# Self-attention of a decoder block: x split by token tile, projections placed elsewhere in a head group, and the transposed scores masked by a GpSimd select

### What is the reference?

```python
q, k, v = (proj(Wq), proj(Wk), proj(Wv))          # 16 heads of 32
q = q * cos + _rotate_half(q) * sin
k = k * cos + _rotate_half(k) * sin
att = jnp.einsum('bhqd,bhkd->bhqk', q, k) / math.sqrt(hd)
mask = jnp.triu(jnp.full((T, T), -jnp.inf, dtype=att.dtype), k=1)
att = jax.nn.softmax(att + mask, axis=-1)
out = jnp.einsum('bhqk,bhkd->bhqd', att, v)
out = out.transpose(0, 2, 1, 3).reshape(B, T, D)
return out @ Wo.T
```

### What does the change do?

- Mask: the matmul that adds the mask to the transposed scores goes. After each exponential, a GpSimd `affine_select` puts zeros in the diagonal 128 x 128 block in place, and the products with v wait for it.
- Projections: 5 matmuls after each of the 8 score steps, 4 ahead of the turned maxima and 4 behind them, none between transposed scores. Each tile of 12 matmuls waits for its own PSUM bank and, in the last head group, for its own tile of x.
- x: batches 1 to 3 are split in four token tiles, two in the third head group and two in the fourth.
- Start: x and the weights arrive by chunk of the inner dimension, staged in `rows`, and the first projection goes chunk by chunk. The output weights are split at the end of the first group, and `rows` is loaded after that.
- The copy of v moves from ScalarE to VectorE, and the loop over batches 1 and 2 is written out.

```diff
...
+        staged = rows[:, :, :].rearrange("p t d -> p (t d)")
+        assert DC * HG * GW + HG * D == NT * D
+
+        def w_places(c):
+            return staged[:, c * HG * GW:(c + 1) * HG * GW], wqkv[:, 0, c, :], wqkv[:, 1, c, :]
+
+        def wo_places():
+            return staged[:, DC * HG * GW:], *(wo[:, part, :, :].rearrange("p g n -> p (g n)") for part in range(2))
+
+        def x_places(b, i):
+
+            if b == 0:
+                return x_raw[:, i, :], x_sp[:, 0, i, :], x_sp[:, 1, i, :]
+            some = slice(i * P, (i + 1) * P)
+            return x_raw[:, :, some], x_sp[:, 0, :, some], x_sp[:, 1, :, some]
...
-        def groups(body, finish):
-
-
-            def run(eng):
+        def groups(body):
+            for b in range(B):
                 for hg in range(HG):
-                    body(0, hg, hg == 0, False)
-                with eng.Fori(1, B - 1) as b:
-                    for hg in range(HG):
-                        body(b, hg, False, False)
-                for hg in range(HG):
-                    body(B - 1, hg, False, hg == HG - 1)
-                finish()
-            return run
+                    body(b, hg, b == 0 and hg == 0, b == B - 1 and hg == HG - 1)
...
-                sp.dma_start(x_raw[:, :, :], xT[0]).then_inc(x_in, 16)
-                for n in range(W_LOADS):
-                    if n == DC:
-                        sp.wait_ge(w_lo, 3)
-                    elif n >= 3:
-                        sp.wait_ge(w_lo, n - 2)
-                    slot, place, _, _ = weight_load(n)
-                    sp.dma_start(place, wqkvT[:, n, :] if n < DC else woT).then_inc(w_in[slot], 16)
-                    if n == 2:
-                        sp.dma_start(cos_t[:, :, :], rope[0]).then_inc(tables_in, 16)
-                        sp.dma_start(sin_t[:, :, :], rope[1]).then_inc(tables_in, 16)
-                sp.dma_start(rows[:, :, :], x).then_inc(rows_in, 16)
-                with sp.Fori(1, B) as b:
-                    sp.wait_ge(x_lo, b)
+                for c in range(DC):
+                    sp.dma_start(x_raw[:, c, :], xT[0, :, c, :]).then_inc(chunk_in[c], 16)
+                    sp.dma_start(w_places(c)[0], wqkvT[:, c, :]).then_inc(chunk_in[c], 16)
+                sp.dma_start(cos_t[:, :, :], rope[0]).then_inc(tables_in, 16)
+                sp.dma_start(sin_t[:, :, :], rope[1]).then_inc(tables_in, 16)
+                sp.dma_start(wo_places()[0], woT).then_inc(wo_in, 16)
+                for b in range(1, B):
+                    sp.wait_ge(x_lo, b * TT)
                     sp.dma_start(x_raw[:, :, :], xT[b]).then_inc(x_in, 16)
+                    if b == 1:
+                        sp.wait_ge(w_lo, DC + 1)
+                        sp.dma_start(rows[:, :, :], x).then_inc(rows_in, 16)
...
-                nc.gpsimd.affine_select(out=mask_kq[:, :], in_=mask_kq[:, :], compare_op=ALU.is_ge, fill=MASKED,
-                                        base=0, pattern=[[1, P]], channel_multiplier=-1).then_inc(const_pool, 1)
-
-                def lo_x(b):
-                    pool.wait_ge(x_hi, b + 1)
-                    nc.gpsimd.tensor_tensor(x_sp[:, 1, :, :], x_raw[:, :, :], x_sp[:, 0, :, :].bitcast(F32),
-                                            ALU.subtract).then_inc(x_lo, 1)
+
+                def lo_x(b, i):
+                    pool.wait_ge(x_hi, b * TT + i + 1)
+                    src, hi, lo = x_places(b, i)
+                    nc.gpsimd.tensor_tensor(lo, src, hi.bitcast(F32), ALU.subtract).then_inc(x_lo, 1)
...
+                def hide_later(g, kc):
+                    for h in range(GH):
+                        block_of = p_t[:, h, p_at[kc]:p_at[kc] + P]
+                        pool.wait_ge(exped, g * GH * TT + kc * GH + h + 1)
+                        nc.gpsimd.affine_select(out=block_of, in_=block_of, compare_op=ALU.is_ge, fill=0.0, base=0,
+                                                pattern=[[1, P]], channel_multiplier=-1).then_inc(hidden, 1)
+
                 def group(b, hg, first, last):
                     g = b * HG + hg
+                    if hg == HG - 1 and not last:
+                        lo_x(b + 1, 2)
+                        lo_x(b + 1, 3)
                     if not first:
                         lo_out(g - 1, (hg - 1) % HG)
-                    if not last:
-                        lo_q(g + 1)
-                    if hg == HG - 2 and not (isinstance(b, int) and b == B - 1):
-                        lo_x(b + 1)
-
-                lo_x(0)
+                    if hg == HG - 2 and b < B - 1:
+                        lo_x(b + 1, 0)
+                        lo_x(b + 1, 1)
+                    for kc in range(TT):
+                        hide_later(g, kc)
+                        if kc == TT - 2 and not last:
+                            lo_q(g + 1)
...
-                def split_x(b):
-                    act.wait_ge(x_in, b * 16 + 16)
-                    act.wait_ge(projected, b * (HG * TT))
-                    nc.scalar.activation(x_sp[:, 0, :, :], x_raw[:, :, :], ACT.Copy).then_inc(x_hi, 1)
-
-                def keep_v(g, par):
-                    act.wait_ge(projected, g * TT + TT)
-                    if not isinstance(g, int) or g >= 2:
-                        act.wait_ge(summed, g - 1)
-                    nc.scalar.activation(v[:, par, :, :], proj_ps[:, :, QK:GW], ACT.Copy).then_inc(v_copied, 1)
+                def hi_x(b, i):
+                    if b >= 1:
+                        act.wait_ge(x_in, b * 16)
+                        act.wait_ge(projected, (b * HG - 1) * TT + i + 1)
+                    src, hi, _ = x_places(b, i)
+                    nc.scalar.activation(hi, src, ACT.Copy).then_inc(x_hi, 1)
+
+                def hi_wo():
+                    src, hi, _ = wo_places()
+                    act.wait_ge(wo_in, 16)
+                    nc.scalar.activation(hi, src, ACT.Copy).then_inc(w_hi, 1)
...
+                    if hg == HG - 1 and not last:
+                        hi_x(b + 1, 2)
+                        hi_x(b + 1, 3)
                     if not first:
                         hi_out(g - 1, (hg - 1) % HG)
+                    if hg == HG - 2 and b < B - 1:
+                        hi_x(b + 1, 0)
+                        hi_x(b + 1, 1)
...
-                            if n == 1 and not last:
-                                keep_v(g + 1, (hg + 1) % 2)
                             if n == 2 * GH + 1 and not last:
                                 hi_q(g + 1)
-                    if hg == HG - 2 and not (isinstance(b, int) and b == B - 1):
-                        split_x(b + 1)
-
-                split_x(0)
-                for n in range(W_LOADS):
-                    slot, place, hi, _ = weight_load(n)
-                    act.wait_ge(w_in[slot], 16 * (n // 3 + 1))
-                    nc.scalar.activation(hi, place, ACT.Copy).then_inc(w_hi, 1)
-                keep_v(0, 0)
+                    if g == 0:
+                        hi_wo()
+
+                for c in range(DC):
+                    act.wait_ge(chunk_in[c], 32)
+                    hi_x(0, c)
+                    src, hi, _ = w_places(c)
+                    nc.scalar.activation(hi, src, ACT.Copy).then_inc(w_hi, 1)
                 hi_q(0)
-                act.wait_ge(w_lo, W_LOADS)
-                groups(group, lambda: hi_out(NG - 1, HG - 1))(act)
+                groups(group)
+                hi_out(NG - 1, HG - 1)
...
-                for n in range(W_LOADS):
+                def lo_w(n, places):
                     dve.wait_ge(w_hi, n + 1)
-                    _, place, hi, lo = weight_load(n)
-                    nc.vector.tensor_tensor(lo, place, hi.bitcast(F32), ALU.subtract).then_inc(w_lo, 1)
+                    src, hi, lo = places
+                    nc.vector.tensor_tensor(lo, src, hi.bitcast(F32), ALU.subtract).then_inc(w_lo, 1)
+
+                for c in range(DC):
+                    dve.wait_ge(x_hi, c + 1)
+                    src, hi, lo = x_places(0, c)
+                    nc.vector.tensor_tensor(lo, src, hi.bitcast(F32), ALU.subtract).then_inc(x_lo, 1)
+                    lo_w(c, w_places(c))
 
                 def rotate(g):
                     dve.wait_ge(projected, g * TT + TT)
-                    dve.wait_ge(v_copied, g + 1)
...
+                    if g >= 2:
+                        dve.wait_ge(summed, g - 1)
+                    nc.vector.tensor_copy(v[:, g % 2, :, :], proj_ps[:, :, QK:GW]).then_inc(v_copied, 1)
...
+                    dve.wait_ge(rows_in, 16)
...
+                    if g == 0:
+                        lo_w(DC, wo_places())
...
+                by_column = [(tt, c, n) for c in range(DC) for tt in range(TT) for n in range(3)]
 
                 def project(g, hg, start, stop):
 
-                    for tt, c, n in products[start:stop]:
+                    for tt, c, n in (products if g >= 1 else by_column)[start:stop]:
+                        if g == 0 and tt == 0 and n == 0:
```

(85 more changed lines are left out.)

### Where does the old version spend its time?

One profiled execution on the slowest core, in us unless ns is written; L12 is line 12 of the kernel. 1 busy time (PEld: TensorE's weight loads), 2 busy tenths in 40 slices (PEclk: granted clock), 3 DMA queues, 4 the chain that ended last, 5 costly groups with the idle time before them and its releaser, 6 DMA issues. The chain is left out here.

```text
span 1601.3 us, 25465 instructions
## 1 busy us (share of the span) xinstructions
PE 1405.1 (88%) x9093; PEld 1166.7 (73%) x9093; DVE 1009.1 (63%) x1681; ACT 656.5 (41%) x1037; POOL 258.8 (16%) x229
## 2 busy tenths in 40 slices
PE   2898998899899858999999974699999999998990
PEld 2665666666666437888888863599999999997770
DVE  4665555566556456564646356677777777775677
ACT  3334243234423424332424133466656566564222
POOL 1001002000100011010100000222222222221662
PEclk9999999999999878999999997599999999999995
DMA  6000000000000024030313030467878778784654
GB/s 275 1 1 27 1 1 27 2 1 1 1 1 1 1 79 147 20 120 27 124 42 103 1 113 33 171 237 283 290 274 282 291 273 279 278 283 163 186 173 142
DMA packets 61597, 190.41 MB, mean 119 GB/s; under 512 B 7112, under 2 KB 7116, under 8 KB 60624
## 3 DMA queue, kind: packets, MB, share of 16 engines
q1 hardware_dynamic: 48880, 147.93, 25.4%
q0 software_dynamic: 12640, 41.43, 8.8%
HBM read 156.30 MB, written 33.03 MB: 118 GB/s over the span
## 5 line engine op out<-in xcount | busy, mean ns | idle before, releaser
L415 PE MATMUL proj_ps<-wqkv,x_sp 128*128 128x384 f32 x768 | 174.2, 362 | 26.4 <-DVE wo L297 26.4
L1510 DVE TENSOR_TENSOR e_w_sp<-e_w_raw,e_w_sp 128x1024 fp32r<-128x1024 f32 x141 | 169.0, 1222 | 20.4 <-ACT e_w_sp L1468 13.9
L967 PE MATMUL c_score_ps<-ct,x_t 128*128 128x402 f32 x768 | 159.3, 360 | 0.0
L1454 POOL DMA_INDIRECT e_x_g<-x_rows,e_index x94 | 103.2, 1097 | 322.5 <-DVE e_index L1521 307.9
L1468 ACT ACTIVATE e_w_sp<-e_w_raw 128x1024 fp32r<-128x1024 f32 x141 | 146.0, 1059 | 19.9 <-DMA e_w_raw<-w_experts 19.6
L415 PEld LDWEIGHTS proj_ps<-wqkv,x_sp 128*128 128x128 f32 x768 | 134.9, 199 | 26.3 <-issue 26.3
L986 PE MATMUL c_out_ps<-cr,weigh_t 128*128 128x512 f32 (+1 forms) x624 | 147.3, 394 | 1.4 <-DVE weigh_t L826 1.4
L967 PEld LDWEIGHTS c_score_ps<-ct,x_t 128*128 128x128 f32 x768 | 140.9, 194 | 7.1 <-issue 5.3
L1569 PEld LDWEIGHTS e_gate_ps<-e_x_t,e_w_sp 128*128 128x128 f32 x1128 | 140.5, 191 | 5.9 <-DVE e_x_t L1531 1.8
L371 DVE TENSOR_REDUCE row_max<-score_ps 128x1 f32<-128x128 f32 (+3 forms) x256 | 114.3, 483 | 47.7 <-PE score_ps L448 46.0
L1569 PE MATMUL e_gate_ps<-e_x_t,e_w_sp 128*128 128x256 f32 x1128 | 142.1, 282 | 1.4 <-DVE e_x_t L1531 1.4
(11 more groups left out here) (207 smaller groups left out, 2229.1 us busy)
## 6 DMA issues: line engine op xcount, KB each, us to landing
e_w_raw<-w_experts SPq DMA_DIRECT2D x141, 512.0 KB, 5.8
y_rows<-e_y SPq DMA_DIRECT2D x47, 512.0 KB, 2.8
raw<-ctxT SPq DMA_DIRECT2D x16, 800.5 KB, 4.3
raw<-ctx_rows SPq DMA_DIRECT2D x16, 768.0 KB, 4.7
x_raw<-xT SPq DMA_DIRECT2D x4, 1024.0 KB, 5.0
rows<-x_rows SPq DMA_DIRECT2D x1, 4096.0 KB, 14.1
x_rows<-rows SPq DMA_DIRECT2D x4, 1024.0 KB, 6.1
out<-rows SPq DMA_DIRECT2D x4, 1024.0 KB, 5.2
```

What stands on the lines that cost most here:

```text
L415: mm = nc.tensor.matmul(proj_ps[:, tt, 0:GW], x_sp[:, xs, c, tt * P:(tt + 1) * P], wqkv[:, ws, c, hg * GW:(hg + 1) * GW], start=(c == 0 an ...
L967: mm = nc.tensor.matmul(score_ps[:, f, 0:MQ], x1_t[:, xs, c, qt * P:(qt + 1) * P], ct[:, cs, c, f * MQ:(f + 1) * MQ], start=False, stop=(c ...
L1454: nc.gpsimd.indirect_dma_start(x_g[:, par, half, :], None, x2_rows, bass.IndirectOffsetOnAxis(ap=index[:, par, half:half + 1], axis=0)).th ...
L1510: nc.vector.tensor_tensor(w_sp[:, par, part, 1, :], w_raw[:, par, part, :], w_sp[:, par, part, 0, :].bitcast(F32), ALU.subtract).then_inc( ...
```

### How fast was the old version?

| what | value |
|---|---|
| time, median of 3 runs | 1604.87 us (1603.40 to 1604.93) |
| time of the profiled execution | 1603.19 us |
| span of that execution | 1601.3 us |
| TensorE matmul, busy | 1405.1 us (88%) |
| VectorE, busy | 1009.1 us (63%) |
| ScalarE, busy | 656.5 us (41%) |
| GpSimd, busy | 258.8 us (16%) |
| granted TensorE clock, mean | 0.941 of full speed |

### What did the forecast say?

TensorE was taken to bound the head groups, loading and splitting the start. Gains of 16 - 3 + 16 + 11 + 9 + 2 = 51 us, none hidden, led to 1555 us, range 1536 to 1578.

### Did it help?

The edit saved 3.0% of the run time.

| kernel | time, median | runs | against before |
|---|---|---|---|
| before | 1604.13 us (1599.71 to 1604.93) | 4 | |
| changed | 1554.62 us (1553.10 to 1557.65) | 4 | 0.9699, 95% interval 0.9676 to 0.9723 |

The account below looks back on a forecast made before the run.

Parts of the forecast that it names:

- Start: Start of the kernel: the first projection ends near 20.5 us instead of 36.5, 16 us won.
- Output weights' split behind the first group: Between groups 0 and 1: splitting the output weights there, by ScalarE and VectorE, gives back about 3 us.
- Split of x by token tile: Three waits for the split of x, 8.6 us, vanish, as does ScalarE's long copy there: 9 us won.
- Written-out loop: Loop over batches 1 and 2: writing it out may bring 2 us more.
- Projections put into two idle stretches of each group: In 15 groups, projections fill idle stretches of 0.60 and 0.85 us: 1.1 us each won, about 16 us.
- Mask swap: Each group: mask matmuls cost TensorE about 1.6 us, waits charged at 0.9 us; 0.7 us won, 11 us in all.
- The strongest way to be wrong: At 64 waits of products with v: selects held up by VectorE, 1.1 us each, about 1615 us; slower has chance 0.04.

### Why the prediction came out right in its sum, and where its steps missed

The forecast was 1555 us within 1536 to 1578; the changed kernel took 1554.6 us against 1604.1 us before. The main cause of the 49.5 us, two thirds of it, is that TensorE stands still for less time at the start of the self-attention and no longer at the batch boundaries and at the turn of the loop: with the mask matmul and the old projection places put back, the kernel still took only 1570.6 us, 33 us under the one before. The new projection places and the mask swap together brought the other 16.0 us. The prediction had put 24 us on the first part and 27 us on the second; the two errors nearly cancelled.

- **Start, 16 us forecast: right.** The prediction let the fourth weight chunk land at about 13.5 us and the projection end near 20.5. The copies of that chunk began at 14.5 us, and the projection ended at 20.7 us instead of 36.5; the first scores came 16.3 us earlier. This is read from the two traces; the start alone wasn't put back.
- **Output weights' split behind the first group, -3 us forecast: the size right, in part by luck.** The group that follows takes 31.25 us where an ordinary one takes 27.84: 3.4 us. The prediction charged the work of ScalarE and VectorE; TensorE stopped for 1.86 us, and some 1.6 us came from a slow stretch behind the stop (4 us at a mean granted clock of 0.57). In a kernel that splits x of a batch in one piece again, the same stop was followed by no slow stretch, and the same group took 29.66 us.
- **Split of x by token tile, 9 us forecast: the mechanism right, the size too small.** The step priced only the wait of 3 us at each of three batch boundaries. With the whole split put back alone the kernel took 1571.2 us, 16.6 us more; some 12 us of that stand at the three boundaries, and about 6 us in four slow stretches of later transposed scores, of which the changed kernel's own profiled execution has three. In the trace before, a boundary group took 5.3 us more than an ordinary one (34.2 against 28.9): 2.96 and 0.53 us of stops, and about 1.8 us in the 8 us behind them, where the mean granted clock was 0.66. The clock was the term left out. The Trainium skill, "TensorE: Matmul & The Clock Gate", Part 1, says that TensorE falls to 1.2 GHz when idle and is released to 2.4 GHz by activity; the trace agrees: five weight loads of 0.82 us took 1.53 us behind a stop of 2.20 us.
- **Written-out loop, 2 us forecast: about 6 us by the traces.** The turn of the loop held TensorE for 3.78 us in the trace before, and the group behind it, 7 us of it at a mean granted clock of 0.51, took 2.4 us more than its like; nothing like it is left. Here too the clock was left out. The loop alone wasn't put back.
- **Projections put into two idle stretches of each group, 16 us forecast (1.1 us a group): 13.1 us.** With the old places put back alone the kernel took 1567.8 us, and a group 0.88 us more. Of the two holes the first, 0.60 us, is gone and the second shrank from 0.85 to 0.15 us. But moving 9 of the 13 projections that stood between the turned maxima and the second pair of transposed scores bared a wait of 1.01 us for ScalarE's copy of the maxima. Without the swap of the mask the places are worth less: 0.6 us a group.
- **Mask swap, 11 us forecast (0.7 us a group): less than half of it came.** With the mask matmul put back alone the kernel took 1559.7 us: 5.1 us, 0.29 us a group. The prediction charged the removed matmuls with their weight load of 0.10 us each, 1.6 us a group. Leaving the mask out altogether (1541.7 us) shows that, with the new places, they were worth 28.13 - 27.07 = 1.06 us a group, 0.07 us each. Part of them had run in a pause: the wait of 1.01 us ahead of the second pair of transposed scores was 0.59 us with the mask matmuls in. The waits for the selects cost 0.77 us, near the 0.9 us charged, and where the prediction put them: the next score matmuls cover them at three of four products, and the last one bears it. With the old places the swap was worth nothing, a coupling that a sum of separate terms can't see. There VectorE's add ran beside the last select ahead of the first product, which took 0.78 us, and the product waited 0.66 us instead of 0.18.
- **VectorE's copy of v wasn't priced.** With places and mask undone a group still takes 28.7 us instead of 28.8 to 28.9, some 2 us in all. ScalarE's copy of v (0.60 us) used to stand between two exponentials, and without it the first product with v comes 0.17 us sooner after the first transposed score (4.03 instead of 4.20 us). The copy alone wasn't moved back.
- **The strongest way to be wrong, selects held up by VectorE at over 1 us for each product:** selects beside VectorE's add did take 0.82 us instead of 0.29, but at a product whose wait was covered. The Trainium skill, "Trainium Architecture — The Big Picture", "What this means for kernel authors", says that VectorE and GpSimd contend for a shared port pair under an exclusive lock. That fits this row. Its cost to the end was nearly nil in the changed kernel and about 0.5 us a group with the old projection places.

### What carries over to other kernels?

Price a stop of TensorE at its length plus the slow stretch that may follow it, and read the granted clock of the microseconds behind it: 1.86 us of stop cost 3.4 us in one kernel and 1.8 us in another. When work is moved to fill one hole, look at what it covered in its old place, because a wait can come out there. When an operation leaves the bounding engine for another one, its gain is what the chain loses, not its busy time, and the hand-over costs most at the last link, where no further work stands in between.

### What did the runs show of the hardware?

- Behind stops of TensorE's weight loads of 2.20, 2.96 and 3.78 us the mean granted clock was 0.72 over 6 us, 0.66 over 8 us and 0.51 over 7 us. Behind one of 1.86 us it was 0.57 over 4 us in the changed kernel and stayed at 1.00 in the kernel with x split whole, with the same work in the same place.
- In three head groups of the profiled execution of the changed kernel (4, 7 and 8) the transposed scores took 13.0 us instead of 11.5, at a lower clock without a long stop ahead of it. Busy time by stretch of group 7, granted clock third from the right:

```profile
255.40:258.70 3.30, 2.43 (x7) 1.04 (x6) 3.20 (x6) 3.00 (x6) 1.25 (x4) 1.00 0.02 5
258.70:260.60 1.90, 1.90 (x9) 0.20 (x8) 1.83 (x4) 0.68 (x2) 1.13 (x3) 0.54 0.00 0
260.60:262.90 2.30, 2.30 (x15) 0.72 (x11) 1.44 (x3) 0.87 (x2) 0.58 (x2) 0.64 0.00 0
```

  Ahead of it TensorE was busy for 2.43 of 3.30 us, in pieces. The longest idle piece was 0.60 us, at the pause of 1.01 us in the weight loads that the moved projections bared. Four traces have that pause, and leaving out the last group, each of them shows such a stretch in these steps: the changed kernel three, the one with x split whole four, the one with the mask left out and the one with the subtraction for q's low part moved to VectorE one each, in the first group. The four traces without it (the kernel before, and those with the mask matmul back, with the old projection places, and with both) show none. It costs 1.5 us each time. That the moved projections cause it is likely but wasn't shown by an edit that fills this pause alone.
- An `affine_select` of 128 x 128 float32 on GpSimd took 0.29 us alone and 0.78 to 0.82 us where VectorE's add of two SBUF tiles ran beside it. A weight load of TensorE that waited for it started 0.05 to 0.06 us after its end.
